# Ternary weights held in one signed tensor and turned by one product a block

## The edit

`below` now gets `(w < -thr) - above`, the negated ternary weight, by one VectorE instruction with two tensors, for w1 and w2; it is turned by one product with the negative identity. The last block, half w1 and half w2, is compared twice and subtracted on GpSimd. For w3, `above` gets `(w > thr) - below`, turned with the identity; VectorE waits there for `below`, which GpSimd makes. TensorE makes one product a block, 34 in place of 68.

```diff
-                return [(above12[:, c, k * P:(k + 1) * P], below12[:, c, k * P:(k + 1) * P])
+                return [(below12[:, c, k * P:(k + 1) * P], nident_bf)
                         for k, c in (divmod(i, NCH) for i in range(lo, hi))]
-            return [(above3[:, k, c * P:(c + 1) * P], below3[:, k, c * P:(c + 1) * P])
+            return [(above3[:, k, c * P:(c + 1) * P], ident_bf)
                     for c, k in (divmod(i, KD) for i in range(lo, hi))]
...
-                    for q, (hi, lo) in enumerate(ternary_blocks(n)):
-                        o = FILL_BANKS[n][:, q * P:(q + 1) * P]
-                        pe.matmul(o, hi, ident_bf[:, :], start=True, stop=False)
-                        last = pe.matmul(o, lo, nident_bf[:, :], start=False, stop=True)
+                    for q, (block, unit) in enumerate(ternary_blocks(n)):
+                        last = pe.matmul(FILL_BANKS[n][:, q * P:(q + 1) * P], block, unit[:, :], start=True, stop=True)
                     last.then_inc(prep_full, 1)
...
-            pe.wait_ge(tails_ready, 2)
+            pe.wait_ge(tails_ready, 3)
             turn_ternary(range(3, len(FILLS12)))
...
                 pe.wait_ge(ternary_ready, 6)
-                pe.wait_ge(below3_ready, 2)
...
+            def less(out, src, t, c, op, other, done):
+
+                wait_alone(dve, *done)
+                dve.scalar_tensor_tensor(out=out, in0=src, scalar=t[:, c:c + 1], in1=other, op0=op, op1=ALU.subtract)\
+                   .then_inc(ternary_ready, 1)
+
...
-            compare(below12[:, 0:HC, :], w12_n[:, 0:HC, :], nthr, 0, ALU.is_lt)
+            less(below12[:, 0:HC, :], w12_n[:, 0:HC, :], nthr, 0, ALU.is_lt, above12[:, 0:HC, :], (ternary_ready, 1))
             dve.wait_ge(thr_ready, 8)
             compare(above12[:, HC:2 * HC, :], w12_n[:, HC:2 * HC, :], thr, 1, ALU.is_gt)
             z_low(1, (0,))
-            compare(below12[:, HC:2 * HC, :], w12_n[:, HC:2 * HC, :], nthr, 1, ALU.is_lt)
+            less(below12[:, HC:2 * HC, :], w12_n[:, HC:2 * HC, :], nthr, 1, ALU.is_lt, above12[:, HC:2 * HC, :],
+                 (ternary_ready, 3))
             z_low(1, (1,))
...
             dve.wait_ge(thr_ready, 10)
-            compare(above3[:, :, 0:H], w3_n[:, :, :], thr, 2, ALU.is_gt)
-            compare(above3[:, :, H:H3], w3_n[:, :, HC * P:H], thr, 2, ALU.is_gt)
+            less(above3[:, :, H:H3], w3_n[:, :, HC * P:H], thr, 2, ALU.is_gt, below3[:, :, H:H3], (below3_ready, 1))
+            less(above3[:, :, 0:H], w3_n[:, :, :], thr, 2, ALU.is_gt, below3[:, :, 0:H], (below3_ready, 2))
...
-            for t, out, op in ((thr, above12, ALU.is_gt), (nthr, below12, ALU.is_lt)):
-                pool.tensor_scalar(out[:, 2 * HC, :], w12_n[:, 2 * HC, :], t[:, 3:4], None, op).then_inc(tails_ready, 1)
+            pool.tensor_scalar(above12[:, 2 * HC, :], w12_n[:, 2 * HC, :], thr[:, 3:4], None, ALU.is_gt)\
+                .then_inc(tails_ready, 1)
+            pool.tensor_scalar(below12[:, 2 * HC, :], w12_n[:, 2 * HC, :], nthr[:, 3:4], None, ALU.is_lt)\
+                .then_inc(tails_ready, 1)
+            wait_alone(pool, tails_ready, 2)
+            pool.tensor_tensor(below12[:, 2 * HC, :], below12[:, 2 * HC, :], above12[:, 2 * HC, :], ALU.subtract)\
+                .then_inc(tails_ready, 1)
             inv_std2(0)
```

## The computation

```python
def _quantize(w):
    gamma = jnp.mean(jnp.abs(w))
    return jnp.clip(jnp.round(w / (gamma + EPS)), -1.0, 1.0)

def _bitlinear(x, w):
    return jnp.matmul(x, _quantize(w).T)

x1 = _bitlinear(x, w1)
x2 = _bitlinear(x, w2)
hidden = jax.nn.sigmoid(x1) * x2
return _bitlinear(hidden, w3)

# the layer
x = x + _L0_attn_ref(_layernorm(x, axis=-1), L0_attn_w_attn, L0_attn_w_o)
x = x + _L0_ffn_ref(_layernorm(x, axis=-1), L0_ffn_w1, L0_ffn_w2, L0_ffn_w3)
```

## The kernel as it stood

| | before |
|---|---|
| median of the runs | 239.06 us |
| profiled execution, its own time | 238.87 us |
| its span in the profile | 237.1 us |
| TensorE matmul busy (PE) | 228.8 us, 96% |
| VectorE busy (DVE) | 190.3 us, 80% |
| ScalarE busy (ACT) | 126.8 us, 53% |
| GpSimd busy (POOL) | 121.1 us, 51% |
| granted TensorE clock | 1.000 |
| pair of `at_lo` on GpSimd, first step (41.85 us) | 2.26 us |
| GpSimd idle ahead of `veps` at 30.73 us | 1.70 us |
| `w3` comparisons on VectorE, 36.00 to 38.33 us | 2.33 us |
| first `hid` product on VectorE starts | 39.02 us |
| turning products at the start of a fill, spacing | 0.06 us |

### One profiled run, no edit

How to read it: one execution, slowest core, us unless ns; L and a number is a source line. 1 busy time by engine, 2 the same in 40 slices (tenths; PEclk the granted TensorE clock), 3 DMA queues, 4 the chain that set the end, 5 groups by cost and what they waited for, 6 DMA issues and landing times.

```text
span 237.1 us, 4590 instructions
## 1 busy us (share of the span) xinstructions
PE 228.8 (96%) x1506; PEld 187.0 (79%) x1506; DVE 190.3 (80%) x387; ACT 126.8 (53%) x226; POOL 121.1 (51%) x141
## 2 busy tenths in 40 slices
PE   7899998998899999999999999999999999999994
PEld 7789788886797589767987699758977798769573
DVE  2789997799898898898898898898899855674353
ACT  2575657654354645556444735655545746355470
POOL 2720874957526744377326732575436804466350
PEclk9999999999999999999999999999999999999999
DMA  6973540000404221240306040321205030200202
GB/s 217 345 245 98 170 168 13 1 0 4 88 0 98 83 56 35 41 136 0 88 0 177 0 88 0 88 88 29 60 8 168 3 88 0 88 6 0 88 3 88
DMA packets 17646, 17.55 MB, mean 74 GB/s; under 512 B 1120, under 2 KB 17376, under 8 KB 17632
## 3 DMA queue, kind: packets, MB, share of 16 engines
q1 hardware_dynamic: 16816, 16.58, 24.8%
q10 hardware_dynamic: 816, 0.79, 1.0%
HBM read 7.41 MB, written 4.19 MB: 49 GB/s over the span
## 4 chain that ended last, share of the span: by engine, by line
PE 82%; DVE 9%; DMA 2%; POOL 2%; issue 2%; ACT 2%; SPq 0%; DVEq 0%
PE a_bank L337 32%; PE up L421 30%; PE d_bank L441 16%; DMA wat<-in_L_attn_w_attn_dram 2%; DVE xn L778 2%; PE d_bank L464 2%; DVE hid L888 1%; DVE z_lo L784 1%; DVE turned L792 1%; DVE above L928 1%; DVE below L928 1%; POOL at_lo L1074 1%; DVE stats L766 1%; POOL hid_lo L1067 1%; ACT x2T_hi L583 0%
## 5 line engine op out<-in xcount | busy, mean ns | idle before, releaser
L1067 POOL TENSOR_TENSOR hid_lo<-hid,hid_hi 128x512 f16<-128x512 f32 x39 | 52.1, 1345 | 33.2 <-ACT hid_hi L640 33.0
L421 PE MATMUL up<-x2T_hi,w12T 128*128 128x512 f32 x176 | 54.1, 425 | 0.6 <-ACT w12T L654 0.6
L888 DVE TENSOR_TENSOR hid<-up,gate 128x512 f32<-128x512 f32 (+1 forms) x48 | 32.6, 679 | 19.1 <-ACT gate L630 13.1
L421 PE MATMUL up<-x2T_lo,w12T 128*128 128x512 f16 (+1 forms) x176 | 46.6, 383 | 0.0
L630 ACT ACTIVATE gate<-up 128x512 f32<-128x512 f32 x40 | 23.8, 596 | 30.9 <-PE up L421 30.9
L421 PEld LDWEIGHTS up<-x2T_hi,w12T 128*128 128x128 f32 x176 | 31.9, 189 | 8.5 <-ACT w12T L654 0.8
L1074 POOL TENSOR_TENSOR at_lo<-sc_sq,at_hi 128x512 fp32r<-128x512 f32 (+1 forms) x16 | 19.2, 1226 | 33.0 <-ACT at_hi L622 33.0
L778 DVE TENSOR_SCALAR xn<-xs,mv,rstd 128x256 f32<-128x256 f32 (+1 forms) x64 | 31.5, 545 | 2.3 <-POOL rstd L1052 1.9
L640 ACT ACTIVATE hid_hi<-hid 128x512 fp32r<-128x512 f32 x40 | 25.2, 629 | 13.1 <-DVE hid L888 12.3
L421 PEld LDWEIGHTS up<-x2T_lo,w12T 128*128 128x128 f16 (+1 forms) x176 | 15.8, 109 | 20.5 <-issue 11.3
L441 PE MATMUL d_bank<-w3T,hid_hi 128*128 128x256 f32 x160 | 27.8, 294 | 0.0
(11 more groups left out here) (135 smaller groups left out, 527.3 us busy)
## 6 DMA issues: line engine op xcount, KB each, us to landing
xs<-in_L_attn_x_dram SPq DMA_DIRECT2D x7, 512.0 KB, 3.5
out_dram<-xs SPq DMA_DIRECT2D x7, 512.0 KB, 3.3
w_n<-turned SPq DMA_DIRECT2D x24, 128.0 KB, 2.7
wat<-turned SPq DMA_DIRECT2D x20, 128.0 KB, 2.7
w_n<-in_L_ffn_w_dram SPq DMA_DIRECT2D x2, 640.0 KB, 6.0
w_n<-in_L_ffn_w_dram SPq DMA_DIRECT2D x1, 704.0 KB, 8.2
wat<-in_L_attn_w_attn_dram SPq DMA_DIRECT2D x1, 512.0 KB, 5.5
out_dram<-xs SPq DMA_DIRECT2D x2, 256.0 KB, 2.1
```

Source lines behind the costliest of these rows:

```text
L421: last = pe.matmul(up_bank[n % 2][g][:, :], w[:, k, c, :], part[:, k, :], start=(lows == 0 and k == 0), stop=(lows == 1 and k == KD - 1))
L888: dve.tensor_tensor(hid[rows, n % 2, :], up_bank[n % 2][1 if n < HC else 0][rows, :], gate[rows, n % 2, :], ALU.mult).then_inc(hid_ready, 1)
L1067: pool.tensor_tensor(o, i, h.bitcast(F32), ALU.subtract).then_inc(hid_lo_ready, 1)
```

## A guess before measuring

The prediction took VectorE's set-up comparisons, which TensorE waits for ahead of attention's second half, to bound the kernel where the change acts. Its sum was 239.06 + 1.0 - 0.4 = 239.7 us, range 238.8 to 240.6.

## Timing with the edit

Run time went up by 0.8%.

The changed kernel takes 241.91 us (median of 22 executions, 240.52 to 245.38). The kernel before, run beside it, takes 239.99 us (22 executions, 238.93 to 241.76). The ratio is 1.008, 95% interval 1.0055 to 1.0104: slower by 0.8%, and above the predicted range of 238.8 to 240.6 us. The profiled execution took 241.65 us, with a span of 239.778 us against 237.147 before.

A forecast was written before the change was run, and what follows sets the result against it.

The forecast's parts named there:

- the place: Set-up before the loop over sequences: TensorE waits for VectorE's three comparisons and z_lo, and the second half of attention hangs on them.
- what the removed products bring: 34 of 68 weight-turning products on TensorE removed, 0.06 us each, 2.0 us in all; little of it counts.
- GpSimd and w3: VectorE waits for GpSimd's 3.90 us comparison, ending 1.63 us before the hidden product; about 1.5 us of work just fits.
- GpSimd's added subtraction: The subtraction added on GpSimd falls into its 1.70 us of idle time.
- The fused comparison: Two VectorE comparisons on the path take a second tensor: 1.40 us each for 1,280 columns, +0.52 and +0.46, together +1.0 us.
- I take 0.4 us back: The plain comparison between the two, slowed beside GpSimd's at_lo, loses part of its 1.04 us excess: 0.4 us given back.
- The base: Time of the kernel before, from which the forecast started: 239.06 us.
- The slower end: Nothing given back and the w3 subtraction misses its gap by a microsecond, moving hidden product and first step: 241.1 us.
- fastest end: All contention between VectorE and GpSimd gone: 238.8 us.
- the change stays within 1%: Whole kernel: no change by the 1% bound, chance 0.92; faster by over 1% 0.03, slower 0.05.

## Looking back

### Why the prediction was wrong

**The main cause.** Two comparisons on VectorE, which the second half of sequence 0's attention waits for, became instructions with a second tensor, 1.54 and 1.69 us in place of 0.88 and 1.02: 1.33 us, which reach the end. With those two put back to plain comparisons, and all else of the change kept, the time is that of the kernel before (ratio 1.0009, interval 0.9973 to 1.0046); counted from the mask instruction on VectorE just ahead of the first of them, that kernel ends after 214.59 us and the kernel before after 214.58. In most executions a second loss follows: TensorE waits 1.27 and 0.87 us for VectorE with 1.3 us of work between, and then runs 3.2 us at a granted clock of 0.50. With products put into those waits that nobody reads, the clock stays at 1.00 in the trace, and from the mask to the end the kernel takes 215.94 us in place of 217.05. So of the 2.47 us lost in the trace 1.36 are the longer comparisons and 1.11 the clock.

**Right: the place.** The prediction had the path run through the comparisons and `z_lo` into the second half of attention, and the shift carried from there to the end; so it was. The executions of the changed kernel at full clock that took 240.5 to 240.7 us, five of 22, lie about 1.5 us above the 238.9 to 239.2 us where the kernel before has its lowest seven.

**Right: what the removed products bring.** The forecast was that little of 2.0 us counts. With the plain comparisons back it was nothing: 0.45 us turned into wait ahead of attention's first half, 0.56 us into wait ahead of the first up product, and the end came where it was.

**Right to 0.14 us: GpSimd and w3.** For w3, VectorE's subtraction had to wait for a comparison on GpSimd, and the forecast was that it just fits ahead of the first hidden product. With the plain comparisons back, that product came 0.14 us later from the mask, and the end did not follow. In the changed kernel the subtraction ends at 41.66 us, where ScalarE's gate, the other input, is ready at 41.62. The chain that ended last now goes through it and GpSimd's 3.89 us comparison, where before it went through the up product and the gate; the two ways are nearly equally long here. GpSimd's added subtraction (0.67 us) fell into idle time as forecast: with the plain comparisons back, 0.85 us of idle time were left.

**Mis-sized: the fused comparison.** The sum had 1.40 us for 1,280 columns, hence +0.52 and +0.46, together +1.0 us; measured were 1.54 and 1.69, +0.66 and +0.67, together +1.33 us. The 1.40 us were drawn out from two short masks, 0.68 us for 512 columns and 0.56 for 384, at 0.94 ns a column. The same two masks of the next step take 0.69 and 0.56 us, which gives 1.47: half of what the first comparison missed lies in that slope, which hangs on a difference of 0.12 us. Both plain and fused, the second comparison takes 0.14 or 0.15 us more than the first; the sum gave both fused ones the same length, and took the plain second as the 0.94 us that it has on the chain, not its whole 1.02. Per column, the plain form takes 0.7 ns (0.88 us) and the fused form 1.2 ns (1.54 us). The Trainium skill, "VectorE: DVE Perf Modes", section "Mode 2×_2P — use both read ports for one tensor", says that an fp32 instruction with one tensor, in SBUF, can use both read ports for two results a cycle, and that one with a second tensor cannot; these durations agree in kind, at 1.75 times and not twice.

**Failed: "I take 0.4 us back".** The plain comparison that stands between the two took 1.92 us beside GpSimd's `at_lo`, against 0.88 us for the same shape. The step assumed that the fused form would leave GpSimd alone, so that GpSimd gets ahead and this comparison has less of it to wait out. The comparison stayed at 1.91 us, and GpSimd's pair of `at_lo` grew from 3.38 to 4.03 us; with the plain form back it was 3.38 again. The Trainium skill, "SBUF — State Buffer", section "Who interferes with whom", says that VectorE and GpSimd share a pair of ports, held exclusively, and that an instruction of VectorE with two inputs in SBUF contends for it with GpSimd's reads. The trace agrees: the 0.65 us that GpSimd lost are the 0.66 us that the comparison gained.

**Missing: the clock.** The prediction named TensorE's waits for VectorE, but priced a delay at its own length. It had no term for the products behind: 1.53 us of attention took 2.45, and the u products that follow, at half clock too, held up ScalarE's copies, which run in order, so that the first up product came another 0.23 us later. The removed products, counted as harmless, seem to have had a hand in it: with each one made twice the first wait was 0.82 us and not 1.27, and a mean clock of 0.993 or less stood in 4 of 12 executions, where the changed kernel has 16 of 22. That rests on these counts alone. The Trainium skill, "TensorE: Matmul & The Clock Gate", section "Part 1: The HAM clock gate (the 'warmup' mystery)", tells of the two levels, 1.2 and 2.4 GHz, set by how busy TensorE has been; the 0.50 of this trace agrees.

**The base and the sum.** The sum started from 239.06 us, the median of three runs; 22 runs of the same kernel have 239.99. So 0.93 us of the 2.2 us by which the time was missed belong to the base. In the traces, where 0.6 us of loss were forecast and 2.47 came, the three steps above make up the rest: 0.33 us too little for the comparisons, 0.4 taken back that did not come, 1.11 for the clock. The slower end that the prediction considered, 241.1 us, was nothing given back and a microsecond lost in w3; the first half of that came, the second did not, so that it is luck that this end lies nearer to the measured time than the forecast. Its fastest end, 238.8 us, does not follow from its terms: 1.0 us more and all 1.04 back give 239.0. That the change stays within 1% held (0.8%, interval 0.55 to 1.04%), but narrowly, and with three steps off: that too is luck.

### What to carry to other kernels

Folding a second tensor into an instruction that ran on one can nearly double its time: here 0.88 us became 1.54, and GpSimd's work beside it took as much longer. Price it from a form near it in length and operands; two short rows, 0.12 us apart, drawn out to 1,280 columns gave 1.40. Work taken from TensorE ahead of a wait turned into wait here (0.45 and 0.56 us), and a longer wait can cost more than its length, as the products behind may run at half the clock (1.11 us); unread products in the wait kept that off in 10 of 12 executions. A change in a set-up stage is judged by the wait that ends last in that stage, not by the product count.

### What the runs showed of the hardware

In the traced execution of the changed kernel the clock fell to 0.50 after waits of 1.27 and 0.87 us with 1.3 us of products between them. It fell during the second half, 0.4 us after TensorE had taken up work again, and not during the waits. The same program had another outcome from execution to execution: 16 of 22 show the lower mean clock, 0.992 or 0.993, and six 0.999 or 1.000.

The first products of the kernel can run at half pace as well: 3.5 and 3.8 us in two of the profiles, 2.0 us in the three others, behind waits of 1.0 and 1.3 us for `w_attn` that are hardly longer than the 0.9 to 1.1 us of the others. The view shows a granted clock of 1.00 in that stretch, but only because the record of the clock begins later: its first entry, at full clock, stands 10.2 and 10.6 us from the start of the span in these two traces, at the end of those products, and at 5.9 to 6.3 us, ahead of them, in the three others. The weight loads say the same: 0.34 us each in the two, as the 0.33 us of the changed kernel's stretch at 0.50, and 0.19 in the three others. That this makes the spread of the kernel before, 238.9 to 241.8 us, was not shown by a trace of one of its longer executions.
